# The padding of the routed rows moves from SP's queue to POOL's

### What is the reference?

```python
x = x + attention(layernorm(x))            # 16 heads, causal, with biases

def ffn(h):                                # h: layernorm(x), 2048 x 256
    probs = softmax(h @ gate_w.T)          # 64 experts
    topk_w, topk_idx = top_k(probs, 8)
    combine = (one_hot(topk_idx, 64) * topk_w[..., None]).sum(axis=1)
    for w13_e, w2_e, c in zip(w13, w2, combine.T):
        g, u = h @ w13_e[:128].T, h @ w13_e[128:].T
        out += c[:, None] * ((silu(g) * u) @ w2_e.T)
x = x + ffn(layernorm(x))
```

### What was edited?

The seven groups of padding are taken out of SP's program, and with them the three batches that were written out for them. POOL issues the padding in its own queue: 24 regions once the padding row and the split of the weights are done, then its eight additions of the output bias, then the other 40 regions. It still waits for all 64 before the first scatter.

```diff
-FILLS = (6, 14, 6, 14, 6, 12, 6)
+FIRST_FILLS = 24
...
-            sp.wait_ge(s_padrow, 1)
-
-            def fill(first, n):
-
-                with sp.Fori(first, first + n) as e:
-                    sp.dma_start(routed[bass.ds(e * REG, CAP), :].rearrange("(p t) d -> p (t d)", p=PT),
-                                 pad_rows[0:PT, :, :].rearrange("p t d -> p (t d)")).then_inc(prefill_done, 16)
...
-            firsts, peeled = [sum(FILLS[:i]) for i in range(len(FILLS))], len(FILLS) // 2
-            fill(0, FILLS[0])
             parts_out(0)
             stacks(0, 0)
             stacks(0, 1)
-            for b in range(peeled):
-                fill(firsts[2 * b + 1], FILLS[2 * b + 1])
-                parts_out(b + 1)
-                stacks(b + 1, 0)
-                fill(firsts[2 * b + 2], FILLS[2 * b + 2])
-                stacks(b + 1, 1)
-            with sp.Fori(peeled, NB - 1) as b:
+            with sp.Fori(0, NB - 1) as b:
                 parts_out(b + 1)
                 stacks(b + 1, 0)
                 stacks(b + 1, 1)
...
+            pool.wait_ge(s_padrow, 1)
+
+            def fill(first, end):
+
+                with pool.Fori(first, end) as e:
+                    pool.dma_start(routed[bass.ds(e * REG, CAP), :].rearrange("(p t) d -> p (t d)", p=PT),
+                                 pad_rows[0:PT, :, :].rearrange("p t d -> p (t d)")).then_inc(prefill_done, 16)
+
+            fill(0, FIRST_FILLS)
             pool.wait_ge(bias_ready, 1)
             pool.wait_ge(s_x0, 16)
             pool.wait_ge(s_xrest, 16)
             for b in range(NB):
                 pool.tensor_tensor(xb[:, b * QT:b * QT + QT, :], xall[:, b * QT:b * QT + QT, :],
                                    bos[:, :].unsqueeze(1).broadcast_to([P, QT, D]), ALU.add).then_inc(xb_ready, 1)
+            fill(FIRST_FILLS, NE)
             pool.wait_ge(prefill_done, 16 * NE)
```

### Where does the old version spend its time?

One profiled execution on the slowest core, in us unless ns is written; L12 is line 12 of the kernel. 1 busy time (PEld: TensorE's weight loads), 2 busy tenths in 40 slices (PEclk: granted clock), 3 DMA queues, 4 the chain that ended last, 5 costly groups with the idle time before them and its releaser, 6 DMA issues.

```text
span 680.5 us, 13581 instructions
## 1 busy us (share of the span) xinstructions
PE 466.1 (68%) x3705; PEld 427.4 (63%) x3705; DVE 481.2 (71%) x1230; ACT 383.8 (56%) x1159; POOL 354.2 (52%) x338
## 2 busy tenths in 40 slices
PE   2285938778989898740798898979899798720000
PEld 1285837667868777530798888879889798610000
DVE  5354645848888786764587788868787778508998
ACT  2274845737878788610686777768678587500000
POOL 6410000027754736477777777777777777750000
PEclk9768887959899898975699999999899899955555
DMA  8999999998798976354898898979889788439882
GB/s 283 228 343 272 331 285 325 322 256 252 205 213 214 188 185 188 102 209 159 276 321 277 260 284 274 283 242 297 264 280 296 245 277 262 148 93 388 296 288 99
DMA packets 74561, 170.25 MB, mean 250 GB/s; under 512 B 12841, under 2 KB 38876, under 8 KB 72480
## 3 DMA queue, kind: packets, MB, share of 16 engines
q1 hardware_dynamic: 57072, 129.97, 64.6%
q0 software_dynamic: 17456, 39.89, 17.5%
HBM read 89.00 MB, written 86.17 MB: 257 GB/s over the span
## 4 chain that ended last, share of the span: by engine, by line
DMA 23%; DVE 18%; issue 10%; POOL 6%; PE 5%; ACT 2%; POOLq 1%; DVEq 0%; SPq 0%; ACTq 0%
DMA pairs<-osb,tok 21%; DVE pair_sum L1184 8%; POOL pairs L430 5%; ACT pr L782 1%; POOL routed L421 1%; DVE osb L1159 1%; PE bank L510 1%; PE bank L664 1%; DVE xlo L1124 1%; DVE wlo L1129 1%; DMA routed<-rows,slots 1%; DVE xb L1188 1%; DMA xall<-pairs 1%; DVE hT L1143 1%; DMA xt<-routed 1%
## 5 line engine op out<-in xcount | busy, mean ns | idle before, releaser
L430 POOL DMA_INDIRECT pairs<-osb,tok x192 | 206.3, 1075 | 58.6 <-issue 54.6
L421 POOL DMA_INDIRECT routed<-rows,slots x128 | 126.1, 985 | 179.1 <-DMA routed<-pad_rows 111.6
L782 ACT ACTIVATE pr<-bank,nm 128x256 f32<-128x256 f32 (+1 forms) x256 | 104.1, 420 | 75.3 <-DVE nm L991 74.8
L517 PE MATMUL bank<-k_stack,q_stack 128*128 128x256 f32 (+1 forms) x256 | 74.2, 365 | 57.3 <-DMA k_stack<-parts 34.3
L517 PEld LDWEIGHTS bank<-k_stack,q_stack 128*128 128x128 f32 x256 | 55.7, 221 | 65.7 <-issue 32.6
L664 PE MATMUL bank<-xhi,whi 128*128 128x336 f32 x256 | 89.0, 348 | 0.0
L664 PE MATMUL bank<-xhi,wlo 128*128 128x336 f32 x256 | 83.6, 326 | 0.0
L664 PE MATMUL bank<-xlo,whi 128*128 128x336 f32 x256 | 83.3, 325 | 0.0
L991 DVE TENSOR_REDUCE nm<-bank 128x2 f32<-128x512 f32 x64 | 44.1, 689 | 54.7 <-PE bank L519 54.1
L674 PE MATMUL bank<-cst,xt 112*128 112x112 f32 x384 | 50.6, 270 | 45.4 <-DVE xlo L1124 23.0
L674 PEld LDWEIGHTS bank<-cst,xt 112*128 112x128 f32 x384 | 41.1, 146 | 51.3 <-DVE xlo L1124 25.1
(11 more groups left out here) (163 smaller groups left out, 1233.4 us busy)
## 6 DMA issues: line engine op xcount, KB each, us to landing
routed<-pad_rows SPq DMA_DIRECT2D x64, 462.0 KB, 9.9
xt<-routed SPq DMA_DIRECT2D x64, 462.0 KB, 4.3
wexp<-experts_dram SPq DMA_DIRECT2D x65, 384.0 KB, 4.7
xall<-pairs SPq DMA_DIRECT2D x8, 1024.0 KB, 5.9
rows<-pairs SPq DMA_DIRECT2D x8, 1024.0 KB, 5.7
q_stack<-parts SPq DMA_DIRECT2D x48, 128.0 KB
k_stack<-parts SPq DMA_DIRECT2D x48, 128.0 KB
parts<-q_parts SPq DMA_DIRECT2D x8, 512.0 KB, 4.7
```

Of the source, the lines that this page charges most:

```text
L421: pool.indirect_dma_start(out=routed, out_offset=bass.IndirectOffsetOnAxis(ap=slots[:, t, k:k + 1], axis=0), in_=rows[:, t, :], in_offset= ...
L430: pool.indirect_dma_start(out=pairs, out_offset=bass.IndirectOffsetOnAxis(ap=tok[k][0:PT, j:j + 1], axis=0), in_=osb[k][0:PT, j, :], in_of ...
L517: pe.matmul(dst[:, h * n:(h + 1) * n], qs[:, 2 * s + h, queries], ks[:, 2 * s + h, 0:n], start=True, stop=False)
L782: last = act.activation(dst[s % 2][:, h, :], src[:, h * n:(h + 1) * n], ACT.Exp, bias=nm[:, s % 2, maxima + h:maxima + h + 1], scale=1.0, ...
```

### How long did it take before?

| | before |
|---|---|
| time, median of 3 runs | 678.11 us |
| time of the profiled execution, and its span | 682.31 us, 680.5 us |
| PE busy, DVE busy, ACT busy, POOL busy | 466.1, 481.2, 383.8, 354.2 us |
| queue of SP (hardware_dynamic): moved | 129.97 MB |
| queue of POOL (software_dynamic): moved | 39.89 MB |
| padding `routed<-pad_rows`: 64 transfers from SP | 462.0 KB each, 9.9 us from issue to landing |
| stacks' loads from `parts`: 96 transfers | 128.0 KB each |
| stores to `parts`: 16 transfers | 512.0 KB each |

### What did the forecast say?

The prediction took DMA transfers to bound the attention stage up to about 150 us. With all else unchanged, 678 us plus 8 us for lost overlap of padding with batches gave 686 us, range 666 to 699.

### Faster or slower?

The kernel now needs 4.3% more time.

The changed kernel takes 707.43 us (median of 4 runs, 705.47 to 709.95) against 677.79 us for the kernel before on the same chip: 1.0428 times as long, 95% interval 1.0356 to 1.0500, or 29.6 us more.

What follows compares the result with a forecast made beforehand.

Steps and rivals of the forecast that it cites:

- The transfers set the pace of the first 150 us: Attention stage, up to about 150 us: transfers set the pace, with a DMA share of 1.07 during padding and 0.77 without.
- A pad takes 1.54 us and a batch's transfers 8.5 us, so that a batch of 28.7 us hides 20 us of padding: Attention stage: at 307 GB/s, 20 pads and a batch give the 39.3 us period; padding beyond about 20 us lengthens periods.
- About 0.4 batch fewer overlaps with the pads: Attention stage: pads spread over about 0.4 batch fewer than the four before, so 0.4 x 20 us = 8 us lost.
- The padding ends 10 to 15 us before 147.8 us: End of padding: some 10 to 15 us earlier than the 147.8 us at which the scatters started before.
- The earlier end gains nothing for the scatters: Scatters after the padding: their earlier start gains nothing, because they wait for the rows of later batches anyway.

### Why was the prediction wrong?

The prediction was 686 us in a range of 666 to 699, and the kernel took 707.43 us. The direction was right; the loss was 29.6 us and not 8.

**The main cause.** The pads, issued early and without pacing in a second queue, keep the DMA engines full beside the parts and stacks (the queries and keys that SP stores to DRAM, and loads back as PE's operands) that the first batches wait for, and those get little: from 60 to 110 us the pads' queue took 86.5% of the engines' time and SP's queue 14.8%. While SP's queue stored the parts, the two went packet for packet (674 against 665 from 80 to 90 us), but a packet of pads held 3.7 kB and one of SP's 1.0 kB. A batch took 40.5 and 39.1 us from the store of its parts to its first scores, against 13.8 and 19.5 us before, and PE's wait for the stacks rose from 34.3 to 65.0 us, 30.7 us against a loss of 29.6 us between the medians (23.3 us between the two profiled executions). One batch of overlap was lost, and the attention stage does not win it back: the engines stand more than half idle once the pads are through (share 0.39 from 140 to 160 us, against 0.93 before), and the last batch's store is 28.9 us late.

**What of it is the time of issue, and what the queue.** With 6 pads first and 58 unpaced in POOL's queue the kernel took 706.48 us; with the same 6 and the other 58 released each time SP had issued a half of the stacks, 694.47 us: the missing pacing costs 12.0 us. The other 17.7 us come with the pads in POOL's queue, where the first 6 also started 9 us later. With these issued nearly as early as before (7.8 us, against 6.5 us), 11.0 us of loss remained (ratio 1.015, interval 0.9 to 2.1%). That loss is clear of noise; that the second queue makes all of it is argued from the packet counts and not shown, as the second group of pads still left 7 us later than SP had issued it. Nor is the second queue needed for a loss: in SP's own queue, with 24 and 30 pads ahead of the first two batches, the kernel took 704.08 us, 23.1 us more than before.

Point by point:

- *The transfers set the pace of the first 150 us.* Right while the pads run (DMA share 1.01 from 60 to 110 us in the changed kernel).
- *A pad takes 1.54 us and a batch's transfers 8.5 us, so that a batch of 28.7 us hides 20 us of padding.* The sum of 39.3 us for 20 pads and a batch fitted the period, but its parts were mis-sized, because one rate of 307 GB/s was used for both. Two windows of the kernel before show them nearly alone, with the engines full in both: pads at 411 GB/s (1.15 us each for 473 kB), stacks at 141 GB/s (11.2 us for a batch's 1.57 MB; in the next 5 us at 120 GB/s).

```profile
26.00:30.00 4.00, 0.00 (x0) 0.00 (x0) 0.25 (x1) 0.00 (x0) 3.67 (x4) 0.50 1.05 141
...
106.00:109.00 3.00, 3.00 (x17) 3.00 (x17) 1.59 (x4) 2.46 (x10) 0.00 (x0) 0.50 1.02 411
```

  20 pads are then 23 us, which leaves 15.6 us of the 38.6 us period for the batch and 13.1 us for a batch to hide.
- *About 0.4 batch fewer overlaps with the pads.* This is the step that failed most. Two batches got through beside the pads, where four had before: two fewer, not 0.4. The prediction let the stacks share the engines about as well as in one queue; they got 15%. At the 66 GB/s of SP's queue from 80 to 90 us (0.66 MB), a batch's parts and the first half of its stacks (1.84 MB) take an estimated 28 us, most of the 40 us seen. Two batches at 13.1 us are 26 us, an estimate by the corrected sizes, against 29.6 us measured. It is only an accounting: by the same one, three batches under the pads should have regained time, and with 6 pads first, where three lay under them, the kernel took 706.48 us.
- *The padding ends 10 to 15 us before 147.8 us.* It ended near 130 us, some 18 us earlier, a little beyond that.
- *The earlier end gains nothing for the scatters.* Right: the first scatter now waits 97.7 us for a batch's rows.
The Trainium skill, page "DMA: Bandwidth & Descriptors", section "Queues, rings and completion order", states that each DMA engine goes round-robin between the queues that have work, and switches only after a whole packet of descriptors. The trace agrees, in the profile's packets: 674 of pads and 665 of SP's from 80 to 90 us, which for these transfers is 2.48 against 0.66 MB. The same page, section "Issuing engines are not separate DMA queues", says that issuing from several engines saves only the sequencer's time of issue. The trace agrees: the pads left SP's program, and no transfer that PE waited for came sooner (the first scores at 59.48 us, against 33.01 us).

### What carries over to other kernels?

Before such a move, price each kind of transfer in a window in which it runs alone, compare the sizes of their packets, and ask how many steps of the waiting engine still fit beside the bulk.

### What did the runs show of the hardware?

- While SP's queue stored a batch's parts beside the pads, the two queues went packet for packet, whatever released the pads: 658 of pads against 656 of SP's (changed kernel, 26 to 36 us), 674 against 665 (80 to 90 us), and 572 against 570 with the pads released by SP's issue and the first six early (92 to 100 us). With packets of 3.7 and 1.0 kB the pads' queue had some 80% of the engines' time and SP's some 20%. While it loaded the stacks, SP's queue put through fewer (432 of pads against 241 from 45 to 50 us in the changed kernel); why is open. No run changed the size of a packet.
- The engines moved more bytes in the slower kernel: 339 GB/s from 60 to 110 us against 308 GB/s before. A full DMA share and a higher rate say nothing about whether the bytes that are waited for go first.
- POOL issued a pad of 462 KB every 0.85 us (0.52 us busy, 0.33 us between), faster than the 1.15 us in which the engines moved one in the kernel before, so its queue backed up and a pad took up to 62.6 us to land.
